# Seven of ten attention groups: the unmasked part of the clamp on GpSimd, the masked part on VectorE

**Trace summary.** One profiled execution on the slowest core, in us unless ns is written; L12 is line 12 of the kernel. 1 busy time (PEld: TensorE's weight loads), 2 busy tenths in 40 slices (PEclk: granted clock), 3 DMA queues, 4 the chain that ended last, 5 costly groups with the idle time before them and its releaser, 6 DMA issues.

```text
span 965.9 us, 17005 instructions
## 1 busy us (share of the span) xinstructions
PE 721.1 (75%) x5748; PEld 441.5 (46%) x5748; DVE 555.7 (58%) x1867; ACT 352.2 (36%) x479; POOL 191.3 (20%) x175
## 2 busy tenths in 40 slices
PE   3667698789869878978887898697686268988700
PEld 2344354545444545545454544444433247766600
DVE  4646656775777667776866777756434423333423
ACT  3013455246235514633551563463342023222200
POOL 4000100010401211040122104014004110037175
PEclk9869779959986996997799799888657579999955
DMA  4500000000000000000000000000000123455514
GB/s 119 217 12 2 11 1 1 12 12 2 22 22 0 11 22 11 0 22 11 11 8 17 18 0 23 12 1 21 14 1 24 51 74 126 128 152 182 191 47 128
DMA packets 33382, 41.91 MB, mean 43 GB/s; under 512 B 7472, under 2 KB 23601, under 8 KB 33216
## 3 DMA queue, kind: packets, MB, share of 16 engines
q1 hardware_dynamic: 22592, 21.51, 7.4%
q10 hardware_dynamic: 6656, 11.55, 3.3%
q0 software_dynamic: 4096, 8.35, 2.6%
HBM read 22.50 MB, written 18.87 MB: 43 GB/s over the span
## 4 chain that ended last, share of the span: by engine, by line
issue 48%; PE 30%; POOL 7%; DVE 7%; ACT 3%; DMA 3%; ACTq 1%; POOLq 0%; DVEq 0%
PE ps L859 5%; PE ps L975 4%; POOL queue_x L523 4%; PE ps L987 4%; PE ps L976 4%; POOL y_got L548 2%; PE ps L709 2%; PE ps L885 2%; DMA queue_x<-xn,put_at 2%; PE ps L796 2%; DVE probs L1103 1%; ACTq L557 1%; PE ps L818 1%; PE ps L739 1%; DVE pt L1292 1%
## 5 line engine op out<-in xcount | busy, mean ns | idle before, releaser
L630 ACT ACTIVATE pt<-ps 128x2048 f32<-128x2048 f32 x80 | 150.2, 1878 | 157.5 <-PE ps L859 157.5
L859 PE MATMUL ps<-qkaT 12*128 12x128 f32 (+3 forms) x1024 | 124.6, 602 | 34.3 <-issue 13.2
L885 PE MATMUL ps<-pt,vv 128*32 128x128 f32 (+3 forms) x1024 | 96.9, 502 | 0.5 <-DVE pt L1198 0.5
L1197 DVE SCALAR_TENSOR_TENSOR pt<-pt,causal 128x1024 f32<-128x1024 f32 (+1 forms) x80 | 84.0, 1050 | 20.5 <-ACT pt L630 19.8
L1103 DVE TENSOR_TENSOR probs<-ps,decay 128x2048 f32<-128x2048 f32 x32 | 73.3, 2291 | 30.8 <-PE ps L739 30.8
L507 POOL TENSOR_TENSOR xr<-xr,b 128x512 f32<-128x512 f32 x8 | 31.0, 3879 | 299.7 <-DVE xn L1076 299.7
L859 PEld LDWEIGHTS ps<-qkaT 12*128 12x128 f32 x1024 | 52.3, 245 | 69.5 <-issue 47.5
L1301 DVE TENSOR_TENSOR pt<-pt,ps 128x320 f32<-128x320 f32 x64 | 31.2, 487 | 83.6 <-ACT pt L689 83.6
L523 POOL DMA_INDIRECT queue_x<-xn,put_at x64 | 74.5, 1164 | 21.6 <-issue 21.6
L1198 DVE TENSOR_SCALAR pt<-pt 128x1024 f32<-128x1024 f32 (+1 forms) x80 | 63.3, 791 | 0.0
L709 PE MATMUL ps<-ident,xn 128*128 128x128 f32 x160 | 31.1, 329 | 41.5 <-DVE xn L1076 27.6
(11 more groups left out here) (177 smaller groups left out, 1217.2 us busy)
## 6 DMA issues: line engine op xcount, KB each, us to landing
queue_x<-pt ACTq DMA_DIRECT2D x10, 512.0 KB, 4.9
pt<-queue_x SPq DMA_DIRECT2D x16, 320.0 KB, 3.5
queue_y<-pt ACTq DMA_DIRECT2D x16, 320.0 KB, 3.9
x_in<-in_x SPq DMA_DIRECT2D x8, 256.0 KB, 2.8
x_mid<-xb SPq DMA_DIRECT2D x8, 256.0 KB, 2.0
pt<-in_w_eg SPq DMA_DIRECT2D x16, 128.0 KB
pt<-in_w_eu SPq DMA_DIRECT2D x16, 128.0 KB
pt<-in_w_ed SPq DMA_DIRECT2D x16, 128.0 KB, 2.0
```

What stands on the lines that cost most here:

```text
L630: S.activation(pt[:, n % SLOTS_PT, :, :].rearrange("p g c -> p (g c)"), quad, ACT.Exp, scale=QK_SCALE)\
L859: m = PE.matmul(ps[:, 4 + g, col:col + T - t0], kaT[r, k, tile_of(c)], qaT[r, k, t0:T], start=True, stop=True)
L885: m = PE.matmul(acc[32 * g:32 * g + 32, t0:T], vv[:, c, u, g, lane_of, :], p[:, g, col:col + T - t0], start=start, stop=stop)
L1197: V.scalar_tensor_tensor(out=own, in0=own, scalar=P_LO, in1=mask, op0=ALU.max, op1=ALU.min)
```

**Old kernel.**

- time, median of 3 runs: 965.16 us (964.37 to 965.71)
- time of the profiled execution: 967.68 us, span 965.9 us
- mean granted TensorE clock: 0.837
- busy: TensorE, VectorE, ScalarE, GpSimd: 721.1, 555.7, 352.2, 191.3 us
- chain that ended last: issue 48%, PE 30%, POOL 7%, DVE 7%, ACT 3%
- TensorE idle before the weighing products (L885), for a clamp: 0.5 us
- VectorE idle before the MLP add (L1175, once a row), for TensorE: 52.1 us
- VectorE's masked clamp (L1197): 80 instructions, 84.0 us
- VectorE's unmasked clamp (L1198): 80 instructions, 63.3 us

**Task.**

```python
scores = jnp.einsum('bhqd,bhkd->bhqk', Q, K)
scores = jnp.clip(scores, -80.0, 80.0)
causal = jnp.tril(jnp.ones((S, S), dtype=bool))
scores = jnp.where(causal, scores, -jnp.inf)
weights = jax.nn.softmax(scores / jnp.sqrt(jnp.float32(d_qk)), axis=-1)
attn = jnp.einsum('bhqk,bhkd->bhqd', weights, V)
```

**Change tried.** For groups 0 to 6 of a row VectorE now does only the masked part and raises `pt_ready` behind it. GpSimd waits for the same exponential, does a one-element addition, then the unmasked part, and raises the new signal `rest_clamped`; TensorE waits for both signals ahead of `weigh`. Groups 7 to 9 stay whole on VectorE. The stage `clamp` enters GpSimd's stream at the place that the common order gives it.

```diff
+POOL_CLAMPS = (0, 1, 2, 3, 4, 5, 6)
...
+        pool_two, pool_zero = sb("pool_two", [1, 1]), sb("pool_zero", [1, 1])
...
+        def clamp_parts(n):
+
+            p, kind = pt[:, n % SLOTS_PT, :, :], GROUP_KINDS[n % SLOTS_PT][0]
+            width = 2 * TOK if kind == "third" else T
+            masked = 2 * TOK if kind == "second" else TOK
+            p = p.rearrange("p g (a c) -> p (g a) c", c=width)
+            return p[:, :, 0:masked], p[:, :, masked:width]
+
+        def rests_before(b, n):
+            return len(POOL_CLAMPS) * b + POOL_CLAMPS.index(n)
...
+            def clamp(b, n):
+                if n not in POOL_CLAMPS:
+                    return
+                rest = clamp_parts(n)[1]
+                pool.wait_ge(*emptied(b, f"att{n}"))
+                after(pool, rest_clamped, rests_before(b, n))
+                G.tensor_tensor(pool_two[:], pool_zero[:], pool_zero[:], ALU.add)
+                G.tensor_scalar(rest, rest, P_LO, P_HI, ALU.max, ALU.min).then_inc(rest_clamped, 1)
...
-            stages = {"best": best, "lanes": lanes, "route": route_rows}
+            stages = {"best": best, "lanes": lanes, "clamp": clamp, "route": route_rows}
...
                 pe.wait_ge(pt_ready, GROUPS * b + n + 1)
+                if n in POOL_CLAMPS:
+                    pe.wait_ge(rest_clamped, rests_before(b, n) + 1)
...
-                V.scalar_tensor_tensor(out=own, in0=own, scalar=P_LO, in1=mask, op0=ALU.max, op1=ALU.min)
-                V.tensor_scalar(rest, rest, P_LO, P_HI, ALU.max, ALU.min).then_inc(pt_ready, 1)
+                own, rest = clamp_parts(n)
+                mask = causal[:, 0:own.shape[2]].unsqueeze(1).to_broadcast(list(own.shape))
+                ins = V.scalar_tensor_tensor(out=own, in0=own, scalar=P_LO, in1=mask, op0=ALU.max, op1=ALU.min)
+                if n not in POOL_CLAMPS:
+                    ins = V.tensor_scalar(rest, rest, P_LO, P_HI, ALU.max, ALU.min)
+                ins.then_inc(pt_ready, 1)
```

More of the change, by code:

```diff
@@ L340, in network @@
         raw_ready, rope_ready, key_rope_ready = sem("raw_ready"), sem("rope_ready"), sem("key_rope_ready")
-        pt_ready, pv_done = sem("pt_ready"), sem("pv_done")
+        pt_ready, pv_done, rest_clamped = sem("pt_ready"), sem("pv_done"), sem("rest_clamped")
         xb_taken = sem("xb_taken")
@@ L496, in _ @@
             G.memset(pool_one[:], 0.0).then_inc(fence_g, 1)
+            G.memset(pool_zero[:], 0.0).then_inc(setup_g, 1)
             G.memset(late[:, 0:1024], 0.0).then_inc(zeros_ready, 1)
@@ L500, in _ @@
             G.memset(w_qk[:, Q_COLS - HROW:Q_COLS - ROPE], 0.0).then_inc(setup_g, 1)
-            pool.wait_ge(setup_g, 6)
+            pool.wait_ge(setup_g, 7)
             for s in range(2):
@@ L659, in _ @@
             S.activation(w_v[:], ps[:, 3, 3 * D:4 * D], ACT.Copy).then_inc(setup_s, 1)
-            act.wait_ge(setup_g, 8)
+            act.wait_ge(setup_g, 9)
             act.wait_ge(zeros_ready, 1)
@@ L947, in _ @@
             pe.wait_ge(setup_s, 5)
-            pe.wait_ge(setup_g, 8)
+            pe.wait_ge(setup_g, 9)
             pe.wait_ge(setup_v, 4)
@@ L1089, in lanes @@
                     v.wait_ge(const_in, N_CONST)
-                    v.wait_ge(setup_g, 8)
+                    v.wait_ge(setup_g, 9)
                     V.scalar_tensor_tensor(out=past[:].rearrange("p (h e) -> p h e", h=NH),
```

**Forecast.** The prediction took TensorE, not VectorE, to bound the kernel where the change acts. A gain of 1 to 3 us against 1 to 2 us for added waits summed to near zero: 964.6 us, within 957 to 973 us.

**After the run.** The kernel now needs 7.0% more time.

The kernel took 1,030.34 us (median of 4 runs, 1,026.74 to 1,035.12) against 964.76 us before (4 runs, 958.54 to 965.71): a ratio of 1.0697, 95% interval 1.0634 to 1.076. The change costs 66 us, 7%.

A forecast was written before the change was run, and what follows sets the result against it.

The forecast's parts named there:

- TensorE bounds the stage and VectorE's 46.9 us are off the path: Looped passes: TensorE busy some 88% of the time; taking 46.9 us off VectorE mostly lengthens its idle time.
- The gain of 1 to 3 us: Passes at the ends: the part of VectorE's 46.9 us counted as lying on the path.
- a late group hardly shows: Weighing products: clamped groups ready 0.5 to 3 us later, hardly showing since each product comes several microseconds after its clamp.
- 56 more waits on TensorE cost 1 to 2 us: TensorE's stream: 56 more waits were put at 1 to 2 us, set against the gain.
- a clamp of 1,536 columns takes 1.9 to 3.8 us on GpSimd: GpSimd's one-input clamp: 1.9 us at half the cost a column of a two-input instruction, up to 3.8 us.
- the exclusion stays within 2.3 us of slack: GpSimd's clamps would stall VectorE's two-input instructions, but within the 2.3 us of slack.
- The strongest way to the other side: At 3.8 us, two clamps and the bias add hold VectorE past 2.3 us slack; about 1.2 us a row, 975 us.

**Why the prediction was wrong.**

**The main cause.** The kernel lost 66 us because VectorE stands still while GpSimd clamps. In a looped pass the two clamps of 5.4 us stretched four normalizing instructions of VectorE from 1.1 to 11.29 us, and TensorE waited 8.82 us for the group norm statistics behind them; over the run that wait went from 2.0 to 54.4 us, which is nearly all of TensorE's 53.7 us of added idle time. The other 9.4 us of the longer span are longer matmuls, at a mean granted clock of 0.812 against 0.837. With the same GpSimd instruction on a tile that nothing else reads and nothing waits for, the kernel took 1,056.4 us; with the clamp cut to one column and all signals kept it took 964.9, a ratio of 0.9998 (0.9953 to 1.0043) to the kernel before. With groups 0 and 1 alone given back to VectorE it took 978.0 us, against 960.8 us before on the same chip, and the wait was 2.7 us.

**That TensorE bounds the stage and VectorE's 46.9 us are off the path: right.** With GpSimd's clamp cut to one column VectorE was busy 509.0 us in place of 555.7, and the time did not move. The gain of 1 to 3 us that the forecast counted is too small to be seen in it.

**That a late group hardly shows: right.** TensorE's idle time ahead of the weighing products was 0.5 us before and 0.3 after, for a clamp, and the profile puts none of its waits down to GpSimd's part.

**That 56 more waits on TensorE cost 1 to 2 us: too small to see.** The interval of the same run goes from 4.5 us faster to 4.2 us slower, for the gain and the cost together.

**That a clamp of 1,536 columns takes 1.9 to 3.8 us on GpSimd: too low.** It took 5.38 us, and 3.61 us for 1,024 columns; by the difference that is 3.45 ns a column, (5,378 - 3,611) / 512. The upper bound came from a multiply with two inputs, 1.27 us for 512 columns or 2.5 ns a column, and took it that one input isn't dearer than two. A tensor_scalar with two operations was dearer. This error feeds the next step.

**That the exclusion stays within 2.3 us of slack: this step failed, and it decides the result.** The forecast took the 4.26 us of GpSimd's bias add beside VectorE's clamps for an exclusion between the engines, and said that it works the other way too, on VectorE's two-input instructions, within 2.3 us of slack. The direction was right and the size was not. Instructions with one input were held as well, and they made the largest part: the four of the norm of xb, tensor_scalar instructions, were held for 10.2 us by two clamps of 5.4 us that follow each other, where the forecast had at most 3.8 us a clamp. The slack there was small: before the change the group norm statistics were ready 2.6 us before TensorE came to them in a looped pass, and 0.1 to 2.6 us over the eight rows. The place was wrong too. The forecast measured the slack where VectorE's clamp stood, beside the norm of xr and the dropped blocks, and GpSimd does not inherit that place. VectorE had reached the clamp of group 0 8.6 us after its exponential, because a norm and the whole group norm chain stood before it in its own order; GpSimd has none of that work, and started 0.3 us after the exponential. But neither place had the slack for a hold of 10 us, and with GpSimd held back to the old one the kernel took 1,036.8 us. So it is the length of the hold that sank the forecast, more than the place.

**The strongest way to the other side.** It had the kind of failure right (GpSimd holds VectorE up for longer than the slack), but the place and the size wrong: 1.2 us a row in the router's chain for 975 us, where 13 us a looped pass were lost (a pass took 82.9 us before, by the starts of two bias adds at 465.76 and 548.61, and 95.7 us after, by the starts of two clamps of group 0 at 484.28 and 580.00).

**Would a better place have saved it?** Not the place that the forecast had in mind. With GpSimd held back until the group norm was done, the wait for the statistics fell to 1.7 us, but the clamps then stopped the norm of xr, TensorE waited 59.7 us for normalized rows (27.6 us before), and the time was 1,036.8 us. Not all of that is settled: TensorE was also busy for 41 us more at a lower granted clock, 0.787 against 0.837, and no run separated the two. The 17 us that groups 2 to 6 still cost (977.96 us against 960.84 before on the same chip) were not taken apart either.

**Reading the exclusion.** A clamp of 1,536 columns on GpSimd stopped both VectorE's tensor_scalar instructions and those with two SBUF inputs: the four-column square in the norm took 417 ns on average in place of 172. With a memset of about the same length in its place, the square was back at 173 ns, and the tensor_scalar stayed stopped (3,620 ns in place of 342 for the norm of xb; 1,047.8 us in all). The Trainium skill says this on the page "SBUF — State Buffer", section "Who interferes with whom": a VectorE instruction with two SBUF inputs contends with a GpSimd instruction that reads SBUF, not with one that only writes it, while a 2-port mode contends with GpSimd, and whoever issues first holds the shared pair for the whole instruction.

On which instructions are held, these runs agree, with the numbers above, if the tensor_scalar instructions ran in such a mode, which no trace shows. On how long, they agree for the tensor_scalar instructions of four and more columns beside the changed kernel's clamps of 1,536 columns and beside the memset, which came free when GpSimd's instruction ended, and not for the rest. The four-column instructions with two inputs came free 4.1 us into a clamp of 5.4 us. Beside the clamps of 1,024 columns, 3.61 us long, every VectorE instruction that was held in the changed kernel came free 1.0 to 1.1 us after the clamp had started, and the norm of xr, four tensor_scalar instructions, started behind that and ran in 1.12 us with the clamp still going. In the run with GpSimd held back the same norm began 2.7 us into such a clamp and its instructions came free only at its end. So these clamps leave a gap, from about 1.0 to 2.4 us after their start, and the norm of xr fell into it in the changed kernel by luck of the timing. What makes the gap stays open.

**What to carry to other kernels.**

Work moved to GpSimd takes its place in GpSimd's order, not in that of the engine it left: look at what VectorE does from the moment the input is ready, for as long as the GpSimd instruction lasts, and hold the length of that instruction, and of those that follow it at once, against TensorE's slack there. Here a clamp of 5.4 us held a good part of VectorE's instructions to its end, so reckon with the whole length as the upper bound of what it can cost where VectorE runs a chain of small steps. And before moving work, ask what the relief is worth when it is free: here it was nothing that could be measured.

**What the hardware showed.**

- Clamping (max, then min, fp32, SBUF to SBUF) on GpSimd took 3.45 ns a column, by the difference of 5,378 ns for 1,536 and 3,611 ns for 1,024; VectorE took 0.68 us for 1,024 columns and 0.95 us for 1,536.
- A VectorE tensor_scalar of four columns, 0.17 us when it is free, took 3.44 and 5.42 us beside clamps of 1,536 columns on GpSimd, in the run with GpSimd held back: what it waited for was the end of the clamp, whatever its own size.
- Beside GpSimd's clamps of 1,024 columns (3.61 us), the small tensor_scalar instructions that started 1.0 to 2.4 us after the clamp ran at their usual length, and those that started from 2.6 us on waited for its end.
- Both directions occur: GpSimd's bias add took 4.26 us while VectorE clamped without a pause before the change (3.88 us on average), and 1.42 us on average after it.
- A memset on GpSimd, which reads nothing, stopped VectorE's tensor_scalar (the norm of xb 3,620 ns an instruction in place of 342) but not its tensor_tensor (the square 173 ns).
